# Turning and pooling the gate's choice in two token halves, with the reciprocal applied later

## The diff under test

The choice is no longer divided by the softmax sum before it is turned. VectorE makes `chosen` in two halves of 128 tokens, with the reciprocal of the sum between them; TensorE turns each half as it comes, each into a bank of its own, VectorE copies each half by itself, and the pooling matmuls run over the first half for all batches and then over the second. A new matmul, of the reciprocals (broadcast) against the identity, spreads the reciprocals along a row of 32 partitions; VectorE copies that row to `rec_row`, and the four copies into the block form become multiplications by it. The mask of the masked block form is multiplied by the reciprocal once (`row_rec`), so that the last matmuls can take `chosen`. The matmuls of `x2` into the output now stand after the pooling, and the bias of the first expert weight before the gate's wait. Dummy matmuls: 14 in place of 16 at the gate's wait, 4 in place of 9 at that of the pooled blocks.

```diff
--- before.py
+++ after.py
@@ -41,7 +41,7 @@
 BUSY = {
     "xn_ready": 45, "off_ready": 22, "off_blk_ready": 28, "w_smp_ready": 20, "xs_ready": 8,
     "d_prob_ready": 12, "prob_copied": 3, "t1_ready": 20, "t1_copied": 7, "t2_ready": 12,
-    "picked_ready": 16, "pooled_ready": 9, "hidden_ready": 3, "out2_ready": 15,
+    "chosen_ready": 14, "pooled_ready": 4, "hidden_ready": 3, "out2_ready": 15,
 }
 QK_SCALE = float(DH) ** -0.5
 OFFSET = 1.0 / NK * 0.5 * (IMG - 1)
@@ -257,7 +257,8 @@
         chosen = sb("chosen", [P, M])
         top = sb("top", [P, TOPK])
         rest = sb("rest", [P, M])
-        picked = sb("picked", [P, M])
+        rec_row = sb("rec_row", [C, P])
+        row_rec = sb("row_rec", [P, B])
         picked_t = sb("picked_t", [P, NHALF, P])
         pooled = sb("pooled", [P, EQ, E4, B])
         hidden = sb("hidden", [P, NE, B])
@@ -287,7 +288,8 @@
         vo_ps = bank(5).rearrange("p (g t j) -> p g t j", g=G, t=NT)
         voc_ps = bank(4).rearrange("p (g t j) -> p g t j", g=G, t=NT)
         o_ps = [bank(4 + h, B * C).rearrange("p (b c) -> p b c", b=B) for h in range(NHALF)]
-        pickt_ps = bank(4, 256).rearrange("p (h k) -> p h k", h=NHALF)
+        pickt_ps = [bank(n, P) for n in (4, 3)]
+        recrow_ps = bank(2, P)[0:C]
         out2_ps = bank(7, E4 * C).rearrange("p (e o) -> p e o", e=E4)
         pool_ps = bank(5, P)[0:C]
 
@@ -349,7 +351,8 @@
         t2_ready, t2_turned, g_done = sem("t2_ready"), sem("t2_turned"), sem("g_done")
         t2_copied = [sem(f"t2_copied{t}") for t in range(NT)]
         logits_copied, g_low_ready, g_exp_ready = sem("logits_copied"), sem("g_low_ready"), sem("g_exp_ready")
-        picked_ready, picked_turned, picked_copied = sem("picked_ready"), sem("picked_turned"), sem("picked_copied")
+        chosen_ready, picked_turned, picked_copied = sem("chosen_ready"), sem("picked_turned"), sem("picked_copied")
+        g_rec_ready, rec_spread = sem("g_rec_ready"), sem("rec_spread")
         pooled_done, pooled_ready, hidden_done = sem("pooled_done"), sem("pooled_ready"), sem("hidden_done")
         hidden_ready = sem("hidden_ready")
         out2_done, out2_ready = sem("out2_done"), sem("out2_ready")
@@ -883,27 +886,28 @@
 
             for t in range(NT):
                 mm(y_ps[t], ident, x_nat[:, t], start=False, stop=False, skip_group_check=True)
-            keep_busy("picked_ready", 6)
-            pe.wait_ge(picked_ready, 1)
-            for h in range(NHALF):
-                last = nc.tensor.transpose(pickt_ps[:, h], picked[:, h * P:(h + 1) * P], ident)
-            last.then_inc(picked_turned, 1)
+            mm(hid_ps.rearrange("p q e b -> p (q e) b"), ident, weight("bias1").unsqueeze(2).to_broadcast([P, NE, B]),
+               start=True, stop=False, skip_group_check=True)
+            keep_busy("chosen_ready", 2)
+            for h in range(NHALF):
+                pe.wait_ge(chosen_ready, h + 1)
+                nc.tensor.transpose(pickt_ps[h], chosen[:, h * P:(h + 1) * P], ident).then_inc(picked_turned, 1)
+            pe.wait_ge(g_rec_ready, 1)
+            mm(recrow_ps, g_rec[:, 0:1].to_broadcast([P, C]), ident, start=True, stop=True).then_inc(rec_spread, 1)
+
+            for h in range(NHALF):
+                pe.wait_ge(picked_copied, h + 1)
+                for b in range(B):
+                    last = mm(pool_ps[:, NE * b:NE * b + NE], t2[:, h, b, :], picked_t[:, h, b::B],
+                              start=(h == 0 and b == 0), stop=(h == NHALF - 1), skip_group_check=True)
+            last.then_inc(pooled_done, 1)
+
             x2_rows = x2[:, :, :, :].rearrange("p h b c -> p h (b c)")
             pe.wait_ge(x2_ready, NHALF)
             for t in range(NT):
                 for h in range(NHALF):
                     mm(y_ps[t][:, h * P:(h + 1) * P], x2_rows[:, h, P * t:P * t + P], ident,
                        start=False, stop=False, is_transpose=True, skip_group_check=True)
-
-            pe.wait_ge(picked_copied, 1)
-            for b in range(B):
-                for h in range(NHALF):
-                    last = mm(pool_ps[:, NE * b:NE * b + NE], t2[:, h, b, :], picked_t[:, h, b::B],
-                              start=(h == 0), stop=(h == NHALF - 1))
-            last.then_inc(pooled_done, 1)
-
-            mm(hid_ps.rearrange("p q e b -> p (q e) b"), ident, weight("bias1").unsqueeze(2).to_broadcast([P, NE, B]),
-               start=True, stop=False, skip_group_check=True)
             pe.wait_ge(w1_loaded, 16)
             keep_busy("pooled_ready", 7)
             pe.wait_ge(pooled_ready, E4)
@@ -926,7 +930,7 @@
             keep_busy("out2_ready", 6)
             for t in range(NT):
                 pe.wait_ge(out2_ready, t + 1)
-                mm(y_ps[t], out2_blk[:, B4 * t:B4 * t + B4].rearrange("p b o -> p (b o)"), picked[:, :],
+                mm(y_ps[t], out2_blk[:, B4 * t:B4 * t + B4].rearrange("p b o -> p (b o)"), chosen[:, :],
                    start=False, stop=True, skip_group_check=True).then_inc(y_done, 1)
 
         @block.vector
@@ -1086,25 +1090,35 @@
             ts(g_low[:, :], top[:, 0:1], -1.0, None, ALU.mult).then_inc(g_low_ready, 1)
             link(nc.vector.match_replace(rest[:, :], top[:, :], logits[:, :], TAKEN))
             dve.wait_ge(g_exp_ready, 1)
-            stt(out=chosen[:, :], in0=rest[:, :], scalar=0.5 * TAKEN, in1=g_exp[:, :], op0=ALU.is_le, op1=ALU.mult)
-            link(nc.vector.reciprocal(g_rec[:, :], g_sum[:, :]))
-            ts(picked[:, :], chosen[:, :], g_rec[:, 0:1], None, ALU.mult).then_inc(picked_ready, 1)
-            dve.wait_ge(picked_turned, 1)
-            nc.vector.tensor_copy(picked_t[:, :, :], pickt_ps).then_inc(picked_copied, 1)
+            for h in range(NHALF):
+                tokens = slice(P * h, P * h + P)
+                stt(out=chosen[:, tokens], in0=rest[:, tokens], scalar=0.5 * TAKEN, in1=g_exp[:, tokens],
+                    op0=ALU.is_le, op1=ALU.mult).then_inc(chosen_ready, 1)
+                if h == 0:
+                    nc.vector.reciprocal(g_rec[:, :], g_sum[:, :]).then_inc(g_rec_ready, 1)
+            for h in range(NHALF):
+                dve.wait_ge(picked_turned, h + 1)
+                nc.vector.tensor_copy(picked_t[:, h], pickt_ps[h]).then_inc(picked_copied, 1)
+            dve.wait_ge(g_rec_ready, 1)
+            dve.wait_ge(const_loaded[2], 16)
+            ts(row_rec[:, :], const("row_b"), g_rec[:, 0:1], None, ALU.mult)
+            dve.wait_ge(rec_spread, 1)
+            link(nc.vector.tensor_copy(rec_row[:, :], recrow_ps))
 
             dve.wait_ge(pooled_zeroed, 1)
             dve.wait_ge(pooled_done, 1)
             for e in range(E4):
-                nc.vector.tensor_copy(
-                    pooled[C * e:C * e + C, :, e, :],
-                    pool_ps.rearrange("p (b q e) -> p e q b", q=EQ, e=E4)[:, e]).then_inc(pooled_ready, 1)
+                tt(pooled[C * e:C * e + C, :, e, :],
+                   pool_ps.rearrange("p (b q e) -> p e q b", q=EQ, e=E4)[:, e],
+                   rec_row[:, :].rearrange("p (q e b) -> p e q b", q=EQ, e=E4)[:, e],
+                   ALU.mult).then_inc(pooled_ready, 1)
             dve.wait_ge(out2_done, 1)
             link(tt(own[:, :, :], out2_ps, const("row_slot").unsqueeze(2).to_broadcast([P, E4, C]), ALU.mult))
             link(reduce(out2[:, :], own[:, :, :].rearrange("p e o -> p o e"), AX.X, ALU.add))
             for t in range(NT):
                 batches = slice(B4 * t, B4 * t + B4)
                 tt(out2_blk[:, batches], out2[:, :].unsqueeze(1).to_broadcast([P, B4, C]),
-                   const("row_b")[:, batches].unsqueeze(2).to_broadcast([P, B4, C]), ALU.mult).then_inc(out2_ready, 1)
+                   row_rec[:, batches].unsqueeze(2).to_broadcast([P, B4, C]), ALU.mult).then_inc(out2_ready, 1)
             dve.wait_ge(y_done, 1)
             nc.vector.tensor_copy(y_sb[:, 0, :], y_ps[0]).then_inc(y_ready, 1)
 
```

## The program it belongs to

```python
logits = jnp.einsum('bsd,ed->bse', x, gate_w) + gate_b
probs = jax.nn.softmax(logits, axis=1)                 # over the 256 tokens
vals, idx = jax.lax.top_k(probs.transpose(0, 2, 1), K) # K = 8 tokens per expert
...
pooled = jnp.einsum('bked,bke->bed', gathered, topv)   # chosen tokens, weighted by their probability
...
h = jax.nn.gelu(jnp.einsum('ebd,edh->ebh', h, weight1), approximate=False)
...
out = jnp.einsum('ebh,eho->ebo', h, weight2)
...
weighted = jnp.einsum('beo,bke->bkeo', out, topv).reshape(Bn, K * E, O)
outputs = outputs.at[jnp.arange(Bn)[:, None], flat_idx].add(weighted)
```

## Baseline

| | |
|---|---|
| device time, median of 3 runs | 65.5 us (65.31 to 67.98) |
| device time of the profiled execution | 65.6 us |
| its span | 63.8 us |
| TensorE matmul busy | 53.4 us (84%) |
| VectorE busy | 38.4 us (60%) |
| ScalarE busy | 34.3 us (54%) |
| chain that ended last | PE 45%, DVE 17%, ACT 16%, POOL 7%, DMA 6%, issue 5% |

### Its profile

The page is one execution under the profiler, slowest core; times in us unless marked ns, Lnnn a source line. Parts: engine busy times, 40 slices in busy tenths (PEclk is TensorE's granted clock), DMA queues, the critical chain, the costliest instruction groups (busy, mean ns, idle before and its releaser), DMA issues.

```text
span 63.8 us, 1448 instructions
## 1 busy us (share of the span) xinstructions
PE 53.4 (84%) x584; PEld 43.8 (69%) x584; DVE 38.4 (60%) x93; ACT 34.3 (54%) x70; POOL 21.3 (33%) x44
## 2 busy tenths in 40 slices
PE   3994996996996999999989758689996993999830
PEld 3993885954785899998979655433684682788710
DVE  3278598918499893699701751899968265240720
ACT  0910052969999040069867794995889249001020
POOL 3005389875788999002400000012000950000000
PEclk9999999999999999999999999999999999999999
DMA  0899711100000000000000000000000000000004
GB/s 0 224 192 279 204 51 47 55 10 0 0 0 0 0 10 0 0 0 0 0 0 10 5 5 0 0 0 0 0 0 0 10 0 0 0 0 0 0 10 154
DMA packets 3926, 2.02 MB, mean 32 GB/s; under 512 B 2640, under 2 KB 3792, under 8 KB 3920
## 3 DMA queue, kind: packets, MB, share of 16 engines
q1 hardware_dynamic: 1424, 1.37, 7.1%
q10 hardware_dynamic: 2496, 0.57, 4.2%
HBM read 1.67 MB, written 0.26 MB: 30 GB/s over the span
## 4 chain that ended last, share of the span: by engine, by line
PE 45%; DVE 17%; ACT 16%; POOL 7%; DMA 6%; issue 5%; ACTq 1%; DVEq 0%
DMA wts<-weights 6%; PE ps L730 4%; ACT L505 4%; ACT e_tok L601 4%; PE ps L826 3%; PE ps L774 3%; PE ps L723 3%; PE ps L795 3%; PE ps L752 3%; DVE taps L969 2%; POOL w_smp L465 2%; PE ps L810 2%; PE ps L649 2%; PE ps L901 2%; DVE off L971 2%
## 5 line engine op out<-in xcount | busy, mean ns | idle before, releaser
L649 PE MATMUL ps<-zeros 128*128 128x128 bf16 x220 | 16.0, 231 | 1.0 <-DVE zeros L946 1.0
L649 PEld LDWEIGHTS ps<-zeros 128*128 128x128 bf16 x220 | 14.6, 105 | 1.9 <-DVE zeros L946 1.0
L505 ACT ACT_TABLE_LOAD x8 | 10.3, 1283 | 1.8 <-PEq L1149 1.6
L601 ACT ACTIVATE e_tok<-ps,cst 128x1024 f32<-128x1024 f32 (+1 forms) x5 | 4.4, 941 | 1.1 <-PE ps L819 0.9
L378 POOL TENSOR_TENSOR c_scaled<-ln_c,e_sum 128x256 f32<-128x256 f32 x1 | 0.6, 621 | 11.7 <-DVE e_sum L1062 11.7
L1062 DVE TENSOR_REDUCE e_sum<-e_tok 128x4 f32<-128x1024 f32 x3 | 3.6, 1217 | 0.4 <-ACT e_tok L601 0.3
L1000 DVE COPY_PREDICATED ps<-over,ps 128x608 f32<-128x608 uint32 (+1 forms) x4 | 3.1, 777 | 0.8 <-PE ps L702 0.7
L418 POOL TENSOR_TENSOR wblk<-wts,cst 128x256 f32<-128x256 f32 x3 | 2.3, 763 | 3.7 <-DMA wts<-weights 3.7
L826 PE MATMUL ps<-e_tok,t 128*32 128x256 f32 x32 | 3.1, 385 | 0.2 <-ACT e_tok L601 0.2
L702 PE MATMUL ps<-rpe_blk,minus_hat_rel 128*32 128x168 f32 x64 | 2.8, 316 | 0.5 <-DVE minus_hat_rel L996 0.5
L488 POOL TENSOR_TENSOR o_n<-ln_c,e_rec 128x256 f32<-128x256 f32 x2 | 1.2, 620 | 5.9 <-DVE e_rec L1080 5.9
(11 more groups left out here) (180 smaller groups left out, 125.7 us busy)
## 6 DMA issues: line engine op xcount, KB each, us to landing
w_sb<-weight ACTq DMA_DIRECT2D x1, 256.0 KB, 6.0
w_sb<-weight SPq DMA_DIRECT2D x1, 256.0 KB, 5.3
x_nat<-x_rows SPq DMA_DIRECT2D x8, 32.0 KB
wts<-weights SPq DMA_DIRECT2D x1, 192.5 KB, 4.9
cst<-shape_consts SPq DMA_DIRECT2D x1, 192.0 KB, 4.0
x_sb<-x_rows SPq DMA_DIRECT2D x1, 128.0 KB, 2.5
x_sb<-x_rows ACTq DMA_DIRECT2D x1, 128.0 KB, 2.7
cst<-shape_consts SPq DMA_DIRECT2D x1, 128.0 KB, 5.0
```

Of the source, the lines that this page charges most:

```text
L505: nc.scalar.activation(warm[:, n:n + 1], zeros[:, 0:1], func)
L601: return nc.scalar.activation(dst, scores, ACT.Exp, bias=const("bound"))
L649: mm(bank(n_bank, P), zeros[:, :], zeros[:, :], start=True, stop=True)
```

## Forecast, written ahead of the run

Bound by latency, VectorE and TensorE taking turns: pooling would end near 55.4 in place of 56.05, about 0.65 us saved, less at most 0.05 for the block copies, so about 0.6 saved: 64.9 us, range 64.3 to 65.5.

## On the chip

Run time went down by 1.2%.

| | before | after |
|---|---|---|
| device time, median | 65.48 us | 64.65 us (64.58 to 64.73, 4 runs) |
| ratio after to before | | 0.9883, 95% interval 0.9861 to 0.9904 |
| profiled execution: device time, span | 65.6 us, 63.8 us | 64.59 us, 62.8 us |
| choice begins, first block operation begins, last copy of the output begins | 52.94, 56.14, 61.23 us | 52.71, 55.15, 60.25 us |

The changed kernel is 1.2% faster: by the ratio 0.77 us (0.0117 x 65.5), with an interval of 0.63 to 0.91.

The account below looks back on a forecast made before the run.

Parts of the forecast that it names:

- the spreading of the reciprocals: TensorE, before the pooling: a new two-pass matmul costs about 0.30 us, so pooling starts near 54.2 and not 53.95.
- Dividing later: Between choice and first turn: the change takes the division, 0.36 us, off the chain.
- Halves: Choice to pooling: halves overlap; a VectorE pass over half the columns costs about 0.30 us, second copy ends about 54.27.
- A hand-over left out: First copy to pooling: the copy runs to about 53.95 us, with no time given from there to the pooling.
- Blocks multiplied in place of copied: Four block copies after the pooling: they gain an operand from SBUF, at most some 0.05 us together.
- Moves in the shadow: TensorE around the pooling: x2 matmuls move into the shadow of the block copies, the bias fills a wait; both stay hidden.
- The way to the other side: Both TensorE waits: longer queue makes it late some 0.4 us each, small VectorE operations delay blocks; saving eaten up, 65.8 us.

## Looking back

### Why the prediction was right, and which term was too large

Forecast were 64.9 us and a saving of about 0.6; measured were 64.65 us and, by the ratio, 0.77 us (0.63 to 0.91). Direction, place and mechanism were right; one term, the spreading of the reciprocals, was clearly too large.

- **The main cause.** VectorE and TensorE took turns in a chain of short steps from the gate's choice to the end of the pooling, and the change shortens that chain. From the choice's begin to the first block operation it took 3.20 us before and 2.44 us after, 0.76 us less, which is the measured saving; from there to the last output copy it took 5.09 and 5.10 us.
- **Dividing later.** The forecast took the division (0.36 us) off the chain. Shown: with the halves undone and only the division moved, the stretch took 2.76 us, 0.44 less; from the choice's begin to the first turn it was 0.48 in place of 0.94 us, since the reciprocal (0.09) no longer holds up the turn either, and 0.02 us came back between the pooling and the blocks.
- **Halves.** The forecast let copy and pooling overlap and priced a pass of half the columns at 0.30 us in place of 0.42 to 0.44. Shown: with the division put back and the halves kept the stretch took 2.89 us, 0.31 less, the sum of what three halved steps lost (division 0.06, turn 0.11, copy 0.14). The two parts add up to the whole, 0.44 + 0.31. Most of what the halves give comes from the overlap: with the changed kernel's pooling made to wait for both copies the stretch took 2.66 us, 0.22 more, of the 0.32 more that it took with the halves undone. Whether each half needs a bank of its own was not tried. The halved choice is 0.29 us long in its record, the whole one 0.42. The Trainium skill, VectorE: DVE Perf Modes, section The TRN2 errata, says that VectorE operations on SBUF pay a fixed cost per instruction, and gives (N + 151)/0.96 ns for a float32 `tensor_tensor` addition of N elements, checked there at 512 and 2048. Carried over to the choice, a shorter operation of another kind, that gives an estimate of 0.29 us for 128 and 0.42 for 256, and the trace agrees; the division, of yet another kind, took 0.35 us for 256 and does not follow it.
- **The term that was too large.** The forecast put the new matmul that spreads the reciprocals, 0.30 us, between the turns and the pooling, so that the pooling would begin near 54.2 and not at 53.95: 0.25 us for it. Shown: with that matmul left out, and the pooled values so left without their normalisation, the stretch is only 0.05 us shorter (2.39), and a spreading in one pass in place of two gives the same 2.39. It runs while VectorE copies the halves; the next matmuls begin at 53.82 while its record, whose end the profiler models, goes to 53.98. The Trainium skill, TensorE: Matmul & The Clock Gate, section Step-by-step: what each phase is for, says under its steps DRAIN and NX overlap that the next matmul begins before the one before it has drained; the overlapping records agree.
- **A hand-over left out.** The forecast had the first copy end 53.95 - 52.94 = 1.01 us after the choice began, and gave nothing for the way from there to the pooling. Without the spreading the first copy ended 53.73 - 52.72 = 1.01 us after, as forecast, and the pooling began at 1.06, a hand-over of 0.04 to 0.05 us later. So the two terms together were (0.25 - 0.05) - (1.06 - 1.01) = 0.15 us too long.
- **Blocks multiplied in place of copied.** The forecast allowed 0.05 us for the second operand of the four operations on the blocks. From the first block operation to the first expert weight it took 57.01 - 56.14 = 0.87 us before and 56.02 - 55.15 = 0.87 after: nothing.
- **Moves in the shadow.** The forecast let the four x2 matmuls move from the shadow of one copy into that of the block operations, and the bias fill a wait. That is right for the kernel after. With the moves alone the stretch stayed 3.20 us; with the x2 matmuls put back ahead of the pooling in the changed kernel it grew to 3.12 us. They lay in the shadow of a copy before the change, and would not have after it.
- **The way to the other side**, a TensorE some 0.4 us late at both waits behind x2, bias and dummies, and blocks delayed by the new small operations on VectorE, did not come about. In the changed kernel TensorE still waited 0.29 us for the choice and 0.20 us for the blocks, the small operations ended at 54.31 and the blocks began at 55.15, and even the dummies of before, 16 and 9 in place of 14 and 4, left the time at 64.7 us.

The sum closes: 0.60 forecast + 0.15 (the spreading, less the hand-over to the pooling) + 0.05 (blocks) - 0.03 (the hand-over from the pooling to the blocks, 0.09 us before and 0.12 after) = 0.77 us, against the 0.76 of the trace.

### What to carry to other kernels

In a chain in which two engines take turns, a scaling that commutes with the next step was worth nearly its whole length off the chain (0.44 us here, of 0.36 for the division and 0.09 for the reciprocal), whereas halving a short step took less than half of it off the chain: 0.11 us of a turn of 0.45, 0.14 of a copy of 0.44. Most of what the halves gave came from letting the consumer start on the first half (0.22 of 0.32 us), and that needs its engine free then: the four matmuls that had hidden in the old wait had to move, or 0.68 us were lost. Where the chain goes from one instruction to the one before it on the same engine and their records overlap, the earlier one's length is not what its removal would save (0.34 us in the chain, 0.05 us in the experiment).

### What was not expected of the hardware

A matmul of two passes with 128 columns that needs 0.40 us from its first record to its last cost the matmuls behind it 0.05 us: the next weights were loading 0.19 us after its own did (53.58 and 53.77). And a turn of 128 columns took 0.34 us on the chain against 0.45 for two of them, so the second added 0.11; what the other 0.23 us, paid once, are spent on the traces do not show.
